# Handing on mean and variance ahead of the rounding subtraction on VectorE, in an audio tower kernel

**Profile.** The page is one execution under the profiler, slowest core; times in us unless marked ns, Lnnn a source line. Parts: engine busy times, 40 slices in busy tenths (PEclk is TensorE's granted clock), DMA queues, the critical chain, the costliest instruction groups (busy, mean ns, idle before and its releaser), DMA issues.

```text
span 1139.2 us, 19033 instructions
## 1 busy us (share of the span) xinstructions
PE 1046.9 (92%) x6408; PEld 760.5 (67%) x6408; DVE 1033.1 (91%) x1988; ACT 969.6 (85%) x1480; POOL 540.2 (47%) x277
## 2 busy tenths in 40 slices
PE   5989999999999999999999999999999999996555
PEld 3656776777667767677677767776777677774444
DVE  2536999999999999999999999999999999999985
ACT  2478999999999899999999899999999899988523
POOL 0123554546455554555456554555456454644432
PEclk8898999999999999999999999999999999988676
DMA  1100011020111101020111011020111011101111
GB/s 44 50 7 26 19 42 36 29 65 19 60 35 60 35 25 54 26 69 18 61 35 60 18 36 60 23 65 25 61 34 55 23 36 35 35 19 33 34 34 51
DMA packets 49299, 44.17 MB, mean 39 GB/s; under 512 B 3504, under 2 KB 49203, under 8 KB 49203
## 3 DMA queue, kind: packets, MB, share of 16 engines
q1 hardware_dynamic: 49203, 42.95, 12.0%
HBM read 12.27 MB, written 30.67 MB: 38 GB/s over the span
## 4 chain that ended last, share of the span: by engine, by line
PE 57%; ACT 28%; issue 10%; DVE 4%; DMA 1%; POOL 0%; SPq 0%; ACTq 0%; DVEq 0%; POOLq 0%
PE work L514 14%; PE work L503 11%; PE hbank L479 8%; PE hbank L427 8%; PE work L528 5%; PE work L525 4%; ACT centred L722 4%; ACT L704 3%; ACT out_sb L749 3%; ACT quant_t L729 2%; ACT resid L674 2%; ACT ga L714 2%; PE hbank L472 2%; ACT ga L697 2%; ACT L714 2%
## 5 line engine op out<-in xcount | busy, mean ns | idle before, releaser
L1316 POOL TENSOR_TENSOR rstd<-var_eps,minus_half 117x4 f32<-117x4 f32 x64 | 121.5, 1898 | 341.2 <-DVE var_eps L1032 341.2
L514 PE MATMUL work<-normed,gate_w 128*128 128x468 f32 x512 | 247.1, 587 | 19.2 <-ACT gx L697 12.7
L503 PE MATMUL work<-frames_t,w_centred 128*128 128x468 f32 x512 | 239.8, 593 | 0.9 <-ACT frames_t L664 0.7
L1332 POOL TENSOR_TENSOR scaled<-centred,factor 117x1024 f32<-117x1024 f32 x63 | 171.3, 2719 | 82.6 <-DVE factor L1062 82.6
L1309 POOL TENSOR_TENSOR ratio<-cum 128x936 f32<-128x936 f32 x64 | 150.5, 2352 | 70.1 <-DVE cum L980 70.1
L525 PEld LDWEIGHTS work<-w_mean,frames_t 128*117 128x117 f32 x1024 | 138.7, 185 | 63.4 <-issue 62.1
L479 PE MATMUL hbank<-f_hi,quant_t 128*117 128x256 f32 x504 | 143.3, 318 | 13.7 <-ACT quant_t L729 13.1
L749 ACT ACTIVATE out_sb<-hbank,mean_out 117x256 f32<-117x256 f32 x256 | 109.3, 491 | 39.1 <-PE hbank L479 35.1
L528 PE MATMUL work<-inv_d_col,squares 128*117 128x1 f32 x1024 | 142.4, 243 | 0.0
L1295 POOL TENSOR_TENSOR rstd<-var,minus_half 117x4 f32<-117x4 f32 x64 | 93.2, 1456 | 90.7 <-DVE var L961 90.6
L503 PEld LDWEIGHTS work<-frames_t,w_centred 128*128 128x128 f32 x512 | 91.7, 197 | 63.3 <-issue 59.9
(11 more groups left out here) (134 smaller groups left out, 2232.6 us busy)
## 6 DMA issues: line engine op xcount, KB each, us to landing
out_dram<-out_sb SPq DMA_DIRECT2D x63, 468.0 KB
raw<-x_dram SPq DMA_DIRECT2D x15, 708.0 KB
raw<-x_dram SPq DMA_DIRECT2D x4, 177.0 KB
out_dram<-out_sb SPq DMA_DIRECT2D x4, 117.0 KB
ratio<-L_tok_W_dram SPq DMA_DIRECT2D x1, 256.0 KB, 2.7
rec<-L_ffn_weight_dram SPq DMA_DIRECT2D x1, 256.0 KB
gate_w<-L_attn_ig_w_dram SPq DMA_DIRECT2D x8, 4.0 KB, 1.9
gate_w<-L_attn_ag_w_dram SPq DMA_DIRECT2D x8, 4.0 KB, 1.6
```

Of the source, the lines that this page charges most:

```text
L503: last = mm(o[:, 0:UNIT], w_centred[:, k, m * P:(m + 1) * P], frames_t[:, q % 2, :, 2 * k:2 * k + UNIT // 2], start=(k == 0), stop=(k == 1))
L514: mm(o[:, 0:UNIT], gate_w[:, g, k, :], normed[:, row.parity, k, u * UNIT:(u + 1) * UNIT], start=True, stop=True).then_inc(signal, 1)
L1316: g.tensor_tensor(rstd2[:, :], var_eps[:, :], minus_half[0:TILE, :], ALU.pow).then_inc(rstd2_done, 1)
L1332: g.tensor_tensor(scaled.rearrange("p t (b c) -> p (t b) c", c=BW), centred.rearrange("p t (b c) -> p (t b) c", c=BW), factor[:, :].unsque ...
```

**Starting point.**

- time, median of 3 (lowest to highest): 1135.74 us (1134.61 to 1138.9)
- profiled execution: time, span: 1140.93 us, 1139.2 us
- granted TensorE clock, mean: 0.959
- busy: PE, DVE, ACT, POOL: 92%, 91%, 85%, 47%
- chain that ended last, by engine: PE 57%, ACT 28%, issue 10%, DVE 4%
- POOL rstd (L1316): 64 times, 121.5 us busy, 341.2 us idle before
- ACT centred (L722): 256 times, 99.3 us busy, 23.8 us idle before

**Task.**

```python
h = einsum(frames(x) * hanning, W) + b
h = h + rglru(layernorm(h))          # gates, cumulative products, first-order recurrence
xn = layernorm(h)                    # mean and variance over the 256 values of a row
# blocks of 32 values:
e = floor(log2(amax(|xn|)));  scale = 2**(e - 2) * 2**d
xs = xn / scale
q = sign(xs) * fp4_round(clip(|xs|, 0, 6))
out = h + einsum(scale * q, weight_q) + bias
```

**Modification.** In every unit mean_and_var of unit n (negated mean, then variance) is issued on VectorE ahead of round_subtract of unit n-1 instead of behind it. The opening, the body and the closing are changed alike. The first unit's mean_and_var and the last unit's halved rounding have no such neighbour and stay. Operations, operands and semaphores are the same.

```diff
                 # opening, first of two places
-                on(gated, 4); on(round_subtract, 0); on(mean_and_var, 1); on(round_product, 0); on(gated, 5)
+                on(gated, 4); on(mean_and_var, 1); on(round_subtract, 0); on(round_product, 0); on(gated, 5)
...
             def body(s):
...
                     at(10, gated)
                 elif q == 3:
                     at(11, recurrence_in)
+                at(13, mean_and_var)
                 at(14, round_subtract)
-                at(13, mean_and_var)
                 at(14, round_product)
...
                 # closing, last of twelve places
-                on(stats2_joined, 63); on(round_add, 62); on(round_subtract, 62); on(mean_and_var, 63)
+                on(stats2_joined, 63); on(round_add, 62); on(mean_and_var, 63); on(round_subtract, 62)
                 on(round_product, 62)
```

More of the change, by code:

```diff
@@ L1159, in opening @@
                 on(round_magic, 1); on(stats2_joined, 2); on(round_add, 1); on(recurrence_in, 4)
-                on(round_subtract, 1); on(mean_and_var, 2); on(round_product, 1); on(running_sum, 6, 1)
+                on(mean_and_var, 2); on(round_subtract, 1); on(round_product, 1); on(running_sum, 6, 1)
             def body(s):
@@ L1230, in closing @@
                 on(round_bits, 52); on(stats2, 53, 3); on(round_magic, 52); on(stats2_joined, 53); on(round_add, 52)
-                on(gated, 56); on(round_subtract, 52); on(mean_and_var, 53); on(round_product, 52); on(gated, 57)
+                on(gated, 56); on(mean_and_var, 53); on(round_subtract, 52); on(round_product, 52); on(gated, 57)
                 on(running_sum, 58, 0); on(block_max, 53); on(take_stats, 60); on(block_max_y, 53)
@@ L1235, in closing @@
                 on(round_bits, 53); on(stats2, 54, 3); on(round_magic, 53); on(stats2_joined, 54); on(round_add, 53)
-                on(recurrence_in, 56); on(round_subtract, 53); on(mean_and_var, 54); on(round_product, 53)
+                on(recurrence_in, 56); on(mean_and_var, 54); on(round_subtract, 53); on(round_product, 53)
                 on(running_sum, 58, 1); on(running_sum, 59, 0); on(block_max, 54); on(take_stats, 61)
@@ L1240, in closing @@
                 on(normalise, 61); on(stats2, 55, 1, 2); on(round_bits, 54); on(stats2, 55, 3); on(round_magic, 54)
-                on(stats2_joined, 55); on(round_add, 54); on(round_subtract, 54); on(mean_and_var, 55)
+                on(stats2_joined, 55); on(round_add, 54); on(mean_and_var, 55); on(round_subtract, 54)
                 on(round_product, 54); on(gated, 59); on(block_max, 55); on(take_stats, 62); on(block_max_y, 55)
@@ L1245, in closing @@
                 on(stats2, 56, 1, 2); on(round_bits, 55); on(stats2, 56, 3); on(round_magic, 55)
-                on(stats2_joined, 56); on(round_add, 55); on(round_subtract, 55); on(mean_and_var, 56)
+                on(stats2_joined, 56); on(round_add, 55); on(mean_and_var, 56); on(round_subtract, 55)
                 on(round_product, 55); on(recurrence_in, 58); on(recurrence_in, 59); on(recurrence, 58, 0)
@@ L1251, in closing @@
                 on(stats2, 57, 1, 2); on(round_bits, 56); on(stats2, 57, 3); on(round_magic, 56)
-                on(stats2_joined, 57); on(round_add, 56); on(gated, 60); on(round_subtract, 56)
-                on(mean_and_var, 57); on(round_product, 56); on(gated, 61); on(running_sum, 62, 0)
+                on(stats2_joined, 57); on(round_add, 56); on(gated, 60); on(mean_and_var, 57)
+                on(round_subtract, 56); on(round_product, 56); on(gated, 61); on(running_sum, 62, 0)
                 on(block_max, 57); on(block_max_y, 57); on(recurrence, 59, 0); on(block_inverse, 57); on(gated, 62)
@@ L1256, in closing @@
                 on(round_bits, 57); on(stats2, 58, 3); on(round_magic, 57); on(stats2_joined, 58); on(round_add, 57)
-                on(recurrence_in, 60); on(round_subtract, 57); on(mean_and_var, 58); on(round_product, 57)
+                on(recurrence_in, 60); on(mean_and_var, 58); on(round_subtract, 57); on(round_product, 57)
                 on(running_sum, 62, 1); on(running_sum, 63, 0); on(block_max, 58); on(block_max_y, 58)
@@ L1261, in closing @@
                 on(stats2, 59, 3); on(round_magic, 58); on(stats2_joined, 59); on(round_add, 58)
-                on(round_subtract, 58); on(mean_and_var, 59); on(round_product, 58); on(gated, 63)
+                on(mean_and_var, 59); on(round_subtract, 58); on(round_product, 58); on(gated, 63)
                 on(block_max, 59); on(block_max_y, 59); on(block_inverse, 59); on(recurrence, 60, 1)
@@ L1265, in closing @@
                 on(stats2, 60, 0, 1, 2); on(round_bits, 59); on(stats2, 60, 3); on(round_magic, 59)
-                on(stats2_joined, 60); on(round_add, 59); on(round_subtract, 59); on(mean_and_var, 60)
+                on(stats2_joined, 60); on(round_add, 59); on(mean_and_var, 60); on(round_subtract, 59)
                 on(round_product, 59); on(recurrence_in, 62); on(recurrence_in, 63); on(recurrence, 62, 0)
@@ L1270, in closing @@
                 on(stats2, 61, 3); on(round_magic, 60); on(stats2_joined, 61); on(round_add, 60)
-                on(round_subtract, 60); on(mean_and_var, 61); on(round_product, 60); on(block_max, 61)
+                on(mean_and_var, 61); on(round_subtract, 60); on(round_product, 60); on(block_max, 61)
                 on(block_max_y, 61); on(recurrence, 63, 0); on(block_inverse, 61); on(block_pow, 61)
@@ L1274, in closing @@
                 on(stats2, 62, 3); on(round_magic, 61); on(stats2_joined, 62); on(round_add, 61)
-                on(round_subtract, 61); on(mean_and_var, 62); on(round_product, 61); on(block_max, 62)
+                on(mean_and_var, 62); on(round_subtract, 61); on(round_product, 61); on(block_max, 62)
                 on(block_max_y, 62); on(block_inverse, 62); on(block_pow, 62); on(block_factor, 62)
                 on(stats2, 63, 0, 1, 2); on(round_bits, 62); on(stats2, 63, 3); on(round_magic, 62)
-                on(stats2_joined, 63); on(round_add, 62); on(round_subtract, 62); on(mean_and_var, 63)
+                on(stats2_joined, 63); on(round_add, 62); on(mean_and_var, 63); on(round_subtract, 62)
                 on(round_product, 62)
```

**Estimate beforehand.** No single engine was taken to pace the steady stages; the chain that ended last ran through TensorE and ScalarE, with VectorE 91% busy. Terms: 0.3 - 0.3 = 0 us, so 1135.9 us, range 1132.5 to 1139.5.

**After the run.** Slower: a run takes 2.2% more time than it did.

| | before | after |
|---|---|---|
| time, median of 6 (lowest to highest) | 1135.67 us (1133.16 to 1138.9) | 1163.32 us (1158.18 to 1165.34) |
| ratio, 95% interval | | 1.0225 [1.0204, 1.0247] |
| profiled execution: time, span | 1140.93, 1139.2 us | 1165.21, 1163.4 us |
| VectorE busy | 1033.1 us | 1078.4 us |
| granted TensorE clock, mean | 0.959 | 0.957 |

The kernel is 2.25% slower; the two medians lie 27.7 us apart. The page of the kernel after: busy times, and the chain that ended last, by engine.

The account below looks back on a forecast made before the run.

Parts of the forecast that it names:

- what follows from GpSimd's earlier start: GpSimd's power waits for the variance, but its result is read only after the centred-rows maximum: little follows, no time counted.
- The rival: Strongest way to slower: VectorE paces, pays 2.6 us; GpSimd collisions add 3.9 us: 1142.2 us; over 0.5% slower: chance 0.09.
- Slack in VectorE: Steady stages: VectorE's idle 1.4 us in every fourth unit should swallow the gap's 0.16 us per four units; +0.3 us counted.
- The gap between subtraction and product: On VectorE, a new 0.08 us gap in half the units, 2.6 us of its time; elsewhere the gap merely moves, net 0.
- ScalarE's centring: Named as what could profit, but ScalarE started centring 1.56 us after neg_mean and did not wait for it; no gain counted.
- The drain: Last unit: the 0.37 us stood before amax_y for GpSimd's power goes, counted as -0.3 us.

**Why the prediction was wrong.**

The prediction was 1135.9 us (range 1132.5 to 1139.5), no change. Measured were 1163.32 us against 1135.67 us, ratio 1.0225 [1.0204, 1.0247].

**The main cause.** The variance reaches GpSimd about 1.2 us sooner, GpSimd's power (1.9 us) ends sooner, and its next large operation, the difference over cum, follows without a wait of its own in two of four stages (the power, the move of the means where there is one, the difference). It now starts 0.34 us ahead of the product gx in the one stage, where it used to start 0.92 us behind it. In the other it used to start 0.11 us behind the scan over cum, and now comes 0.95 us ahead of it. VectorE's instruction then stands until the difference is over: 2.67 us and 2.68 us instead of 1.18 and 1.13, 30 times. VectorE's busy time is 45.3 us longer for it (1033.1 to 1078.4), and some 27 us of that reach the kernel's time. With only the variance early the kernel took 1159.22 us (1.0196 [1.0154, 1.0238]) and had the same long instructions. With only the negated mean early it took 1137.02 us (1.0002 [0.9983, 1.0021]) and had none. With VectorE in the changed order and GpSimd's difference made to wait in the loop body for the product, it took 1141.39 us (1.0043 [1.0023, 1.0064]).

**The step that failed: what follows from GpSimd's earlier start.** The prediction followed the power's result (rstd) to its readers, found that it is read only after the maximum over the centred rows, and concluded that little follows. It should have followed the engine's queue: the instruction behind the power is what moved onto VectorE. All the rows for it were in the trace of before. In exactly these two stages the difference stood with no wait of its own right behind the power (741.93 to 743.84, then 743.82) or the small move of the means (713.22 to 713.50, then 713.46). The scan had won by only 0.11 us. And the difference took 2.61 us beside the scan and 1.81 us beside the product that it barely met. That 0.8 us on GpSimd was the sign that one of the two waits for the other.

**A second hold-up inside the first.** A lead of 0.95 us over the scan would leave only 0.8 us of a difference of 1.75 us. But the difference lasted 2.64 us (725.99 to 728.63), as it had come 0.12 us behind VectorE's product gx (725.87 to 727.02). So the scan waited for a difference that had waited for the instruction ahead of the scan, and lost 1.5 us.

**The rival was named and mis-sized.** The way to slower (1142.2 us) had GpSimd's earlier start colliding with VectorE's small operations, 0.06 us in each of 64 units, 3.9 us, with VectorE paying a 2.6 us gap besides. No row stood behind the 0.06 us. The collision is 1.5 us (2.67 - 1.18, 2.68 - 1.13), it hits large operations, and it comes in half of the units of the loop. So the term that was put at 3.9 us of VectorE's time measured 45.3 us, and the sum had it at nothing.

**Which instructions are shut out.** In the Trainium skill, "SBUF — State Buffer", section "Who interferes with whom", a VectorE instruction with two inputs in SBUF contends with a GpSimd instruction that reads SBUF and a reduction never does. The trace agrees: the scan and the product, with two operands in SBUF each, were shut out, while the maximum over the centred rows ran its usual 1.19 us from 714.45, inside a difference that lasted from 713.46 to 716.07. The same section of the Trainium skill also says "Issue order, not op shape, decides who blocks", and by that rule the trace agrees as well: 0.11 us of lead gave the scan 1.19 us and the difference 2.61 us, and a difference that came first gave the scan 2.67 us.

**Slack in VectorE: right, and too small.** The prediction counted on the 1.4 us that VectorE waits for the centred rows once in four units. That held. With both collisions held back in the loop, VectorE's new gap went into it: four units took 64.6 us as before, and the wait shrank from 1.38 to 1.11 us. In the kernel after, though, two collisions take 3.0 us of four units, and the gap 0.24 us: 3.0 + 0.24 - 1.38 = 1.9 us, against 1.7 us measured (66.3 - 64.6). Over some 15 groups of four units that is 25 us of the 27.7. With the difference held back in one stage only, so that one of the two collisions was left, four units took 64.9 us (product shut out) or 65.2 to 65.3 us (scan shut out).

**The gap between subtraction and product: right in kind, a little short.** It was put at 0.08 us in half of the units. From the addition to the product it was 3.43 us before (707.73 to 711.16) and 3.55 us after (721.18 to 724.73), so 0.12 us; where addition and subtraction were neighbours it stayed 2.50 us and 2.49 us, as said. The trace books 2.2 us of idle time for it. With the slack used up, it was no longer free: with only the variance early, an order that has no such gap, four units took 66.1 us against 66.3.

**ScalarE's centring: right.** It had not waited for the negated mean in the loop, and the early negated mean alone changed nothing that shows (1.0002 [0.9983, 1.0021]).

**The drain: right and invisible.** The 0.37 us that the last unit's amax_y waited for the power are gone, beside a loss of 27.7 us.

**What to carry to other kernels.**

When an instruction is moved so that another engine gets its input sooner, read that engine's queue in the timeline, not only the readers of the result: ask which large instruction behind it slides, and which instruction of a neighbour it will then precede. On VectorE and GpSimd, look for pairs that overlap and for the lead that the first one has; a lead of 0.11 us was here a place that a start 1.1 us earlier turned over. Ask as well whether the first one will itself be held up, as its end is what counts. If an early start does harm, a wait on the engine with idle time can give the order back, as it did here for 22 us with two waits in the loop body; the closing, which had none, kept five of the long instructions.

**What the runs showed of the hardware.**

- VectorE's scan or two-tensor product issued inside GpSimd's 128x936 difference ends 0.98 to 1.00 us after the difference, whether it was issued 0.3 us or 0.9 us into it: it waits for the end. In the other order the difference takes 2.6 us, instead of the 1.75 us that it took where a wait for the product kept it clear of both.
- GpSimd's power on 117x4 elements did not shut VectorE out. It lasted from 723.65 to 725.56, and the two-tensor rounding product issued at 724.73, in the middle of it, took its usual 1.23 us and ended 0.40 us after the power. The section "SBUF: two separate sides" of "SBUF — State Buffer" in the Trainium skill has the first of the two hold the shared ports for the whole instruction. For the difference the trace agrees (2.67 us); for this power it does not, and the measurement decides. The power had itself come 0.17 us behind VectorE's two-tensor subtraction (723.48 to 724.70); another power of the same size took 1.02 us (at 730.95). That it had waited for the subtraction fits these numbers, but no run tried it.
- A collision of 1.5 us costs 0.3 us (product) or 0.6 to 0.7 us (scan) alone, and a pair costs 1.7 us with VectorE's gap, in a loop where VectorE has 1.4 us of slack in four units.
